# Per-pixel row vectors spread by transpose and transfers, and attended maps in six steps

## What was changed

For images 1 to 3 (which share the tiles `one[1]`), `spread` becomes one transpose of `rT` into 8 rows of PSUM. ScalarE copies these to `row8`, a transfer on SyncE's queue writes them to a scratch tensor in DRAM, and two more read them back, one for each half, broadcast over 64 partitions into `rowsB`. `layer_norm` and `attn_relu` read `rowsB` in SBUF instead of `row_ps` in PSUM. Image 0 keeps the eight matmuls. The columns of `rT` are reordered to halves first.

The attended maps are made in six steps instead of two: for each of three outputs, the X part (`attended_x`) and the E part (`attended_e`) are separate, each with its own waits. Each half's E part waits for its own two copies; for the last image one copy of each half is done by VectorE. `proj2_a` waits for its inputs one by one. The written orders of all engines are rearranged around this.

```diff
+            def row8_to_all(b, k):
+                s, done = one[1], (rr_s, dd_s)[k]
+                sp.dma_start(row8_dram[b - 1, k], s.row8[:]).then_inc(s_r8[b - 1][k], 16)
+                sp.wait_ge(s_r8[b - 1][k], 16)
+                for n in range(2):
+                    src = row8_dram[b - 1, k, 4 * n:4 * n + 4, :].unsqueeze(0).broadcast_to([SP2, 4, P])
+                    sp.dma_start(s.rowsB[rows(n), :].rearrange("r (t p) -> r t p", t=4), src).then_inc(done.of(b), 16)
...
-            def spread(s, ps):
-
+            def spread(b):
+
+                s = one[SLOT1[b]]
+                if b:
+                    return nc.tensor.transpose(s.row_ps[0:NKT, 0:P], s.rT[:], ident)
                 for t in range(4):
                     for n in range(2):
-                        last = mm(ps[rows(n), t * P:(t + 1) * P],
-                                  s.rT[:, 2 * t + n:2 * t + n + 1].broadcast_to([P, SP2]), ident,
+                        last = mm(s.row_ps[rows(n), t * P:(t + 1) * P],
+                                  s.rT[:, 4 * n + t:4 * n + t + 1].broadcast_to([P, SP2]), ident,
                                   start=True, stop=True)
                 return last
...
+            def attended_x(c, k):
+
+                t = back[SLOT2[c]]
+                pe.wait_ge(*mte_s(c, 3))
+                pe.wait_ge(*(th_s(c, 2), gt_s(c, 2), th_s(c, 3))[k])
+                ps = t.R[TAIL[k]]
+                if k < 2:
+                    mm(ps, pair[c % 2].wmt[:, 0:P], pair[c % 2].X[:, k, :], start=True, stop=False, skip_group_check=True)
+                    return
...
+            def attended_e(c, k):
...
+                if k < 2:
+                    pe.wait_ge(*pe_s(c, 2 * k + 2))
+                    if c == B - 1:
+                        pe.wait_ge(pl_s, k + 1)
...
             def proj2_a(c):
                 t = back[SLOT2[c]]
+                for n in range(2):
+                    pe.wait_ge(*zz_s(c, n + 1))
+                    mm(t.R[TAIL[n]], wph[:, 0:P], t.uu[:, n, :], start=True, stop=False)
                 pe.wait_ge(*zz_s(c, 3))
-                pe.wait_ge(*ae_s(c, 3))
-                for n in range(2):
-                    mm(t.R[TAIL[n]], wph[:, 0:P], t.uu[:, n, :], start=True, stop=False)
...
-                dve.wait_ge(*rbp_s(b, 1))
-
-                v.scalar_tensor_tensor(s.xn[0:SPN, :], s.row_ps[0:SPN, :], one_floor[0:SPN, 0:1], s.cen[:],
+                dve.wait_ge(*(rr_s(b, 32) if b else rbp_s(b, 1)))
+
+                v.scalar_tensor_tensor(s.xn[0:SPN, :], (s.rowsB if b else s.row_ps)[0:SPN, :], one_floor[0:SPN, 0:1], s.cen[:],
...
+            def copy_inverses(b):
+                act.wait_ge(*db_s(b, 1))
+                a(one[1].row8[:], one[1].row_ps[0:NKT, 0:P], ACT.Copy).then_inc(d8_s.of(b), 1)
```

More of the change, by code:

```diff
@@ L333, in build @@
         s_isd = sem("setup_rsqrt")
+        row8_dram = nc.dram_tensor("row8_dram", [B - 1, 2, NKT, P], F32, kind="Internal").ap()
+        s_r8 = [[sem(f"row8_out_{k}_{b}") for k in range(2)] for b in range(1, B)]
         s_wco, s_mz = sem("output_weights_by_quarter"), sem("unused_moments_zeroed")
@@ L474, in _ @@
             load_biases()
+            rstd_to_all(1)
+            inverses_to_all(1)
+            rstd_to_all(2)
             shift_t(0)
             shift_u(0)
+            inverses_to_all(2)
             store(0)
             shift_t(1)
+            rstd_to_all(3)
             shift_u(1)
+            inverses_to_all(3)
             store(1)
@@ L588, in rstd_rows @@
             def rstd_rows(b):
-                s = one[SLOT1[b]]
                 pe.wait_ge(*rT_s(b, 1))
-                spread(s, s.row_ps).then_inc(rbp_s.of(b), 1)
+                spread(b).then_inc(rbp_s.of(b), 1)
             def qk_product(b, k):
@@ L672, in denominator_rows @@
             def denominator_rows(b):
-                s = one[SLOT1[b]]
                 pe.wait_ge(*dr_s(b, 1))
-                spread(s, s.row_ps).then_inc(db_s.of(b), 1)
+                spread(b).then_inc(db_s.of(b), 1)
             def proj1(b):
@@ L873, in sp_out_b @@
                    start=True, stop=True).then_inc(spo_s.of(c), 1)
-            def attended_a(c):
+            def attended_x(c, k):
                 t = back[SLOT2[c]]
-                if c == 0:
-                    pe.wait_ge(s_wco, 1)
[L879 to L882, removed]
-                for n in range(2):
-                    mm(t.R[TAIL[n]], pair[c % 2].wmt[:, 0:P], pair[c % 2].X[:, n, :], start=True, stop=False, skip_group_check=True)
+                pe.wait_ge(*mte_s(c, 3))
[5 more added lines that the diff above has]
+                for n in range(2):
+                    mm(ps[rows(n), :], pair[c % 2].wmt[:, P:C], pair[c % 2].X[:, n, :], start=True, stop=False, skip_group_check=True)
@@ new lines, in attended_e @@
+            def attended_e(c, k):
+                t = back[SLOT2[c]]
+                if c == 0 and k == 0:
+                    pe.wait_ge(s_wco, 1)
+                if k < 2:
+                    pe.wait_ge(*pe_s(c, 2 * k + 2))
+                    if c == B - 1:
+                        pe.wait_ge(pl_s, k + 1)
+                ps, wE, E = t.R[TAIL[k]], pair[c % 2].wE, pair[c % 2].E
+                if k < 2:
+                    r = E_ROWS[k]
+                    mm(ps, wE[r, k, 0:P], E[r, k, :], start=False, stop=True, skip_group_check=True).then_inc(ap_s.of(c), 1)
+                    return
@@ L885, in attended_a @@
                 for n in range(2):
                     r = E_ROWS[n]
[L887 to L900, removed]
+                    last = mm(ps[rows(n), :], wE[r, n, P:C], E[r, n, :], start=False, stop=True, skip_group_check=True)
@@ L1011, in _ @@
             pv(1, 2)
+            denominators(0)
             scores_t(1, 4)
             pv(1, 3)
+            denominator_rows(0)
             scores_t(1, 5)
-            proj1(0)
             pv(1, 4)
             scores_t(1, 6)
+            proj1(0)
             pv(1, 5)
-            group_means(1, 0)
             scores_t(1, 7)
             pv(1, 6)
+            group_means(1, 0)
             pv(1, 7)
+            keep_hot()
+            keep_warm()
+            denominators(1)
+            denominator_rows(1)
             conv1_a(0)
-            denominators(1)
             conv1_b(0)
-            denominator_rows(1)
             transpose_x(0, 0)
+            transpose_x(0, 1)
             keep_hot()
-            transpose_x(0, 1)
             transpose_x(0, 2)
@@ L1069, in _ @@
             ci2b(0, 0)
+            score_rows(2, 6)
+            gram_w(1)
+            score_rows(2, 7)
             ci2b(0, 1)
-            score_rows(2, 6)
             ci2b(0, 2)
-            score_rows(2, 7)
+            max_rows(2)
             ci2b(0, 3)
+            scores_t(2, 0)
             ci2b(0, 4)
[L1076 to L1079, removed]
             scores_t(2, 1)
@@ L1088, in _ @@
             scores_t(2, 5)
-            ci2b(0, 6)
             pv(2, 4)
-            head_scores(1)
             scores_t(2, 6)
             pv(2, 5)
-            norms(1)
-            sp_out_a(0)
+            ci2b(0, 5)
             scores_t(2, 7)
-            map_mean(0)
+            ci2b(0, 6)
+            head_scores(1)
             pv(2, 6)
             pv(2, 7)
-            sp_out_b(0)
-            denominators(2)
+            sp_out_a(0)
+            denominators(2)
+            denominator_rows(2)
+            attended_x(0, 0)
+            norms(1)
+            sp_out_b(0)
+            map_mean(0)
+            attended_e(0, 0)
+            attended_x(0, 1)
+            attended_x(0, 2)
+            attended_e(0, 1)
+            attended_e(0, 2)
             k_norm_rows(1)
-            denominator_rows(2)
-            attended_a(0)
-            attended_b(0)
             proj1(2)
             proj2_a(0)
+            proj2_b(0)
+            group_means(1, 2)
             transpose_attn(1)
-            group_means(1, 2)
+            group_means(0, 3)
             attn_weights(1)
-            proj2_b(0)
             t_weights(1)
-            group_means(0, 3)
+            sp_in(1)
             t_product(1)
-            sp_in(1)
             center(3)
             conv1_a(2)
+            pixel_var(3)
             ci1_product(1)
-            pixel_var(3)
+            conv1_b(2)
+            rstd_rows(3)
+            transpose_x(2, 0)
             ci2a(1)
-            rstd_rows(3)
-            conv1_b(2)
-            transpose_x(2, 0)
+            transpose_x(2, 1)
+            transpose_x(2, 2)
+            gram_x(2)
             qk_product(3, 0)
             qk_product(3, 1)
-            transpose_x(2, 1)
             ci2b(1, 0)
@@ L1129, in _ @@
             score_rows(3, 0)
+            gram_w(2)
+            score_rows(3, 1)
             ci2b(1, 1)
+            score_rows(3, 2)
             ci2b(1, 2)
-            score_rows(3, 1)
             ci2b(1, 3)
+            score_rows(3, 3)
             ci2b(1, 4)
-            score_rows(3, 2)
```

(258 more changed lines are left out.)

247 lines of the change are left out of this document (105 added, 142 removed).

## What the kernel has to compute

```python
# block 1: single-head attention over the first 48 channels
x = x + L0(group_norm(x))
#   xn  = (x_attn - mean_over_channels) / sqrt(var_over_channels + eps)    # rstd: one number a pixel
#   q, k, v = bn(w_qkv @ (xn * ln_w + ln_b))                               # 16, 16, 48 channels
#   attn = softmax(q^T k * scale)                                          # 1024 x 1024
#   out  = (exp(scores) @ v) / denominators                                # one number a pixel
#   y    = bn(w_proj @ relu(concat([out, x_skip])))
# block 2: channel attention, a convolution branch and two gating maps
x = x + L1(group_norm(x))
#   attened = attn @ v + channel_map          # channel_map = cp_out @ (t * ci1 * ci2) + bias
#   attened = attened * sigmoid(spatial_map)
#   conv_x  = conv_x * sigmoid(mean(channel_map))
#   out     = proj @ (attened + conv_x) + bias
```

## Baseline

| | value |
|---|---|
| Time, median of 2 runs | 355.24 us (354.6 to 355.88) |
| The profiled execution: time, span | 351.93 us, 350.0 us |
| TensorE busy | 323.4 us, 92% of the span |
| TensorE weight loads | 159.8 us, 46% |
| VectorE busy | 251.2 us, 72% |
| ScalarE busy | 188.6 us, 54% |
| GpSimd busy | 29.9 us, 9% |
| Chain that ended last | TensorE 71%, ScalarE 14%, VectorE 7%, DMA 3% |
| Mean granted TensorE clock | 0.971 of full speed |

### Its profile

How to read it: one execution, slowest core, us unless ns; L and a number is a source line. 1 busy time by engine, 2 the same in 40 slices (tenths; PEclk the granted TensorE clock), 3 DMA queues, 4 the chain that set the end, 5 groups by cost and what they waited for, 6 DMA issues and landing times.

```text
span 350.0 us, 5229 instructions
## 1 busy us (share of the span) xinstructions
PE 323.4 (92%) x2068; PEld 159.8 (46%) x2068; DVE 251.2 (72%) x447; ACT 188.6 (54%) x354; POOL 29.9 (9%) x39
## 2 busy tenths in 40 slices
PE   6988899999999998999999899999998789889995
PEld 4855434235564445335344444543435365444431
DVE  5589696253995568987884867799586999397363
ACT  4346465756333686478436843665327774584420
POOL 3113000000043100001010500000101001000000
PEclk9899999999998999999999789999999998989999
DMA  8930000000000013000004120000020130013005
GB/s 229 294 81 9 0 2 1 2 0 0 0 3 0 2 32 72 0 2 1 2 0 122 23 50 2 2 0 0 24 68 1 34 70 2 1 34 70 2 16 163
DMA packets 6069, 12.37 MB, mean 35 GB/s; under 512 B 2078, under 2 KB 2718, under 8 KB 5918
## 3 DMA queue, kind: packets, MB, share of 16 engines
q1 hardware_dynamic: 5790, 11.79, 13.0%
q10 hardware_dynamic: 256, 0.26, 0.3%
HBM read 5.32 MB, written 3.15 MB: 24 GB/s over the span
## 4 chain that ended last, share of the span: by engine, by line
PE 71%; ACT 14%; DVE 7%; DMA 3%; issue 2%; POOL 1%; SPq 0%; ACTq 0%; DVEq 0%
ACT pT L2044 6%; PE psR L835 4%; PE psA L650 3%; PE psO L660 3%; PE psB L724 2%; PE psS L660 2%; PE psB L924 2%; PE psA L631 2%; PE psA L835 2%; DVE nmp L1445 2%; DVE dd L1584 2%; PE psA L683 2%; DMA wt<-params_dram 2%; PE psB L712 1%; PE psO L583 1%
## 5 line engine op out<-in xcount | busy, mean ns | idle before, releaser
L1584 DVE SCALAR_TENSOR_TENSOR dd<-spp,wt,dd 112x1024 f32<-112x1024 f32 x32 | 41.7, 1303 | 4.0 <-ACT dd L2188 3.3
L1573 DVE SCALAR_TENSOR_TENSOR cx<-cpA,dw2w,cx 128x1024 f32<-128x1024 f32 x32 | 40.9, 1278 | 1.4 <-ACT cx L2084 1.4
L2044 ACT ACTIVATE pT<-psA 128x1024 f32<-128x1024 f32 x24 | 24.6, 1023 | 13.0 <-PE psA L650 13.0
L1445 DVE TENSOR_REDUCE nmp<-psA 128x2 f32<-128x1024 f32 x20 | 24.5, 1223 | 9.0 <-PE psA L631 8.9
L660 PE MATMUL psO<-pT,vt 128*64 128x512 f32 x96 | 25.6, 616 | 0.2
L1573 DVE SCALAR_TENSOR_TENSOR cx<-cpB,dw2w,cx 128x512 f32<-128x512 f32 x32 | 23.8, 742 | 0.0
L835 PE MATMUL psR<-up,wb 128*32 128x256 f32 (+1 forms) x336 | 22.4, 407 | 0.1
L2465 POOL TENSOR_TENSOR gr<-gvar,mhalf 128x2 f32<-128x2 f32 x8 | 7.3, 908 | 109.0 <-DVE gvar L1387 109.0
L650 PE MATMUL psA<-qs,ks 64*128 64x512 f32 x48 | 12.5, 508 | 2.2 <-ACT qs L2036 0.5
L835 PEld LDWEIGHTS psR<-up,wb 128*32 128x32 f32 (+1 forms) x336 | 10.3, 116 | 8.9 <-issue 3.8
L2465 POOL TENSOR_TENSOR rn<-nrm,mhalf 96x4 f32<-96x4 f32 x4 | 4.9, 1226 | 109.2 <-DVE nrm L1502 109.2
(11 more groups left out here) (436 smaller groups left out, 698.9 us busy)
## 6 DMA issues: line engine op xcount, KB each, us to landing
up<-up SPq DMA_DIRECT2D x12, 200.0 KB, 3.1
x<-x_dram SPq DMA_DIRECT2D x4, 512.0 KB, 7.3
out_dram<-x SPq DMA_DIRECT2D x8, 256.0 KB, 2.1
wt<-params_dram SPq DMA_DIRECT2D x1, 1151.5 KB, 6.6
tp<-tp SPq DMA_DIRECT2D x8, 136.0 KB, 2.4
x<-x_dram SPq DMA_DIRECT2D x8, 128.0 KB, 7.0
out_dram<-x SPq DMA_DIRECT2D x8, 128.0 KB, 2.4
wt<-params_dram ACTq DMA_DIRECT2D x1, 213.5 KB, 5.3
```

Source lines behind the costliest of these rows:

```text
L1445: v.tensor_reduce(s.nmp[:, n, i:NKT:4], score_ps[b][t % 2][:].rearrange("p (r k) -> p r k", r=2), AX_X, ALU.max, negate=True).then_inc(nm_ ...
L1573: v.scalar_tensor_tensor(acc, img, dw2w[:, blk, tap:tap + 1], acc, ALU.mult, ALU.add).then_inc(cv_s.of(c), 1)
L1584: v.scalar_tensor_tensor(acc, t.spp[:, dy:dy + HH, dx:dx + WW], par("w_spdw")[:, tap:tap + 1], acc, ALU.mult, ALU.add).then_inc(dv_s.of(c), 1)
L2044: a(s.pT[t % 2][:], s.scoreT_ps[:], ACT.Exp, scale=QK ** -0.5).then_inc(ex_s.of(b), 1)
```

## Measured

The kernel now needs 4.2% more time.

The changed kernel takes 377.86 us (median of 11 executions, 366.07 to 381.42); the kernel before, in the same comparison, takes 354.49 us (median of 10, 350.55 to 358.35). The ratio on record is 1.0415, 95% interval 1.0304 to 1.0526: it is slower by about 4%. That ratio counts only executions near the quickest of their kernel, two for the changed one (366.07 and 369.68 us, clock 0.939 and 0.935), because the others, with a granted clock of 0.895 to 0.922, take over 1.5% longer; by the medians it is 1.066.

A forecast was written before the change was run, and what follows sets the result against it. The prediction took TensorE, busy for 92% of the span, to bound the kernel. From 355.2 us it took 4 for products removed and 4 at the end, giving about 347 us, range 340 to 354.

The forecast's parts named there:

- Six spreads of 7.4 us against six transposes of 0.8: TensorE, images 1 to 3: spreads removed and transposes put back, net 6.6 us, about 4 of it reaching the end.
- Rows 4.5 to 5 us after the transpose, mostly hidden by the new orders: Images 1 to 3: rows through transfers arrive then instead of after 1.1 us; other products and VectorE work hide most.
- Four us at the end from the six steps: Attended maps: X products run before the copies into E, image 3's copies use two engines; about 2 us per image.
- The rearranged orders may give or take 3 us: Written orders of the engines: an allowance of 3 us either way, with no net term in the sum.
- The way to the other side, three late row sets, 361 us: Transfers exposed at three of six places, about 4 us each, nothing gained at the end; slower by over 2%: chance 0.09.

## Looking back

### Why the prediction was wrong

The main cause of the slowdown is the rearrangement of the written orders, which came with the two mechanisms: under it TensorE runs far more of the time at half clock, and waits more. In the profiled execution the mean granted clock fell from 0.971 to 0.913, a cost of up to 32.6 us against 10.2 (one minus the clock, times the span). Waits between engines in the new orders added 9.2 us of idle TensorE, and 6.4 us of products fewer, counted at full clock, were gained: 22.4 + 9.2 - 6.4 = 25.2, the difference of the spans (375.2 and 350.0). Even the changed kernel's quickest execution, with a span of 364.3 us, had a clock of 0.939: a cost of up to 22.2 us, 12.0 us more than before, in a span 14.3 us longer. The clock of its twelve executions lies between 0.895 and 0.939; that of twenty executions of the kernel before on record lies between 0.952 and 0.983.

That the orders make the loss is shown by three other kernels. With the rows spread by products again and the new orders kept, it still took 373.06 us against 353.27. With the six steps alone, in the old orders, it took 350.92 us against 353.30. With the opening's old orders and four more filler products, and both mechanisms kept, it took 364.73 us instead of 377.86, and TensorE was busy 10.3 us less although it ran more products. In the first 50 us the mean clock was 0.73 in the changed kernel, and 0.97 both in the kernel before and in the one with the old opening: some 12 of the 22.4 us lie there. The clock's cost is an upper bound; with the old opening and the fillers it fell by 15.6 us and TensorE's busy time by those 10.3.

The forecast was 347 us, from 355.2 less 4 for products and less 4 at the end, in a range of 340 to 354. Point by point:

- **Six spreads of 7.4 us against six transposes of 0.8.** The spreads did take 7.4 us and the transposes 1.7, so 5.7 us less by the groups of instructions. Right, with the transposes too small by half. That about 4 us of it reach the end is not shown: in the new orders the kernel took 377.86 us (366.07 to 381.42) with the transfers and 373.06 us (368.83 to 382.10) with the products.
- **Rows 4.5 to 5 us after the transpose, mostly hidden by the new orders.** The broadcast was issued 1.92 us after the transpose began and landed 2.8 us later. In the new orders one of six row sets was late, by 6.8 us; in the old orders all six were, 23.8 us in all, and that kernel took 378.65 us. So the sizes and the hiding were right. The Trainium skill, "DMA: Bandwidth & Descriptors", "Rules for kernel authors", has the rule behind it: issue a transfer early and wait for it late. The traces agree, 6.8 against 23.8 us.
- **Four us at the end from the six steps.** From the last convolution product to the last result it took 16.8 us instead of 18.3, so 1.5 us for the last image; with the six steps alone, in the old orders, that stretch took 17.9 us and the kernel 350.92 us against 353.30, a ratio of 0.9982 (0.9928 to 1.0036). The copies did leave the chain, but the size was wrong: the X and E products themselves, 5.5 us, still run back to back behind the convolution and before the projection. A gain for the image before it is not shown.
- **The rearranged orders may give or take 3 us.** This is the step that failed: with the rows spread by products, so that only the orders and the six steps differed, the kernel took 19.8 us more than the one before by the medians, 4.8% by the ratio (3.5 to 6.0%). The step read the new orders for one thing, whether other work covers the transfers, and took the clock of before for given. The orders that cover them took fillers from between TensorE's products and put a setup operation ahead of image 0's squares. The trace shows a wait of 2.25 us at 12.9 us, and then a clock of 0.50 from 20 to 30 us where it had been 1.00. That wait is not the cause by itself: with it taken away the clock from 20 to 30 us was 0.50 still.
- **The way to the other side, three late row sets, 361 us.** The side was right, the cause was not: no more than one row set was late.

The Trainium skill, "TensorE: Matmul & The Clock Gate", Part 1, says that a gate sets TensorE's clock by how busy it has lately been, between 1.2 and 2.4 GHz, and puts the price of the ramp at the start below 1% of a typical span. The levels agree with the rows, 0.50 and 1.00 of full speed. The price here is larger, because the clock falls again and again: in the profiled executions in nine stretches of 3 us or more, against five before. Up to 12.0 us more even in the quickest execution is 3.4% of 350.0, and the measurement decides.

Open stays which of the moves make the rest. With the old opening and the fillers the kernel is still 11.4 us over the kernel before (364.73 against 353.30); in its profiled execution, 12.6 us longer in span, 6.8 us are clock (17.0 against 10.2) and 6.9 us idle TensorE (33.5 against 26.6), less about a us of work. The old opening and the fillers were not tried one without the other, nor the new orders without the six steps. Taking away the opening's wait alone brought the median to 370.94 us and left the quickest execution where it was (365.57 against 366.07); putting that wait alone into the kernel before gave 349.79 to 361.11 us. So the size of that one wait is not settled.

### What to carry to other kernels

When a change replaces products by a transfer, the orders that hide the transfer are part of its price: cost them as a change of their own, by what TensorE does in each stretch and not only by whether the data comes in time. Short filler products in a sparse stretch can be worth their time: four of them, with the opening's old order, brought the median here from 377.86 to 364.73 us. Before one is moved, look at the granted clock of the stretch behind it. And set busy time, idle time and mean clock of TensorE side by side: here fewer instructions with more busy time pointed to the clock, and more idle time to the orders.

### What the runs showed of the hardware

The same program does not get the same clock each time: the kernel before with one wait more ran at a mean of 0.943 in one execution (359.3 us) and at 0.985 in another (349.79 us on the device). And a busy TensorE can stand at half clock for long: from 20 to 30 us it was busy for 9.04 of 10 us in the changed kernel at 0.50, and for 10.00 of 10 us, at 0.50 too, with the opening's wait taken away.
